# Splitting the layer norm's last step at the end of each phase: two row tiles stay with VectorE, two are finished by ScalarE

## The chip, the cores and the metric

The program runs on the 8 cores of one Trainium2 chip. Each core works on its own sequence, without talking to the others. The metric is the device time of one launch in microseconds, taken from the slowest core; a launch is timed several times and the median is given. All times below are microseconds (us) unless they are marked ns.

## The reference, cut to what matters

There are eight sequences of 512 rows and 128 channels, one for each core. The model is a chain of four attention layers and four feed-forward layers with a layer norm behind each of them:

```python
def _layernorm(x, axis=-1, eps=1e-05):
    m = jnp.mean(x, axis=axis, keepdims=True)
    v = jnp.var(x, axis=axis, keepdims=True)
    return (x - m) / jnp.sqrt(v + eps)

x = L0_attn_X
x = _layernorm(x + _L0_attn_ref(x, ...), axis=-1)
x = _layernorm(x + _L0_ffn_ref(x, ...), axis=-1)
...
x = _layernorm(x + _L3_attn_ref(x, ...), axis=-1)
x = _layernorm(x + _L3_ffn_ref(x, ...), axis=-1)
return x
```

Layers 0, 1 and 3 have 16-head attention, layer 2 has attention with a single head. Layers 0, 2 and 3 have mixtures of experts, layer 1 a gated three-stage network. All of it is in float32.

## The kernel before, in words

**Phases.** Each of the eight layers is a phase of its own: a function that opens a block with one instruction list for each engine. The phases are a0, m0, a1, f1, a2, m2, a3 and m3, in that order. Their names stand in the labels of the semaphores; the trace drops the digit, so `a_rstd` is the tile `rstd` of whichever attention phase ran then, `m_rstd` that of a mixture and `f_rstd` that of f1. At a block's end each engine drains and raises a semaphore; when all five have done so, GpSimd releases them, and they start the next block. So the engine that finishes its list last sets when the next phase begins.

**Between phases** the activations live in `x_sb`, 128 partitions by four row tiles of 128 channels (NT = 4, 512 rows). Each phase begins with four TensorE transposes of `x_sb` and, besides these, ScalarE's copy of a piece of the weights.

**The end of a phase** is the layer norm, in the same order in all eight:

- VectorE takes `bn_stats` of each row tile and `bn_aggr` of each (mean and variance into `mean_var`), and writes variance + eps into `var_eps` (`layer_norm_variance`, lines 58 to 63), which raises `var_ready`.
- GpSimd waits for `var_ready` and raises `var_eps` to the power -0.5 in one instruction on 128x4 elements (line 552 in the 16-head phases, and its like in the others), which writes `rstd` and raises `rstd_ready`. This is the root in what follows.
- VectorE waits for `rstd_ready` and then writes all four row tiles of `x_sb`, each in one instruction that subtracts the mean and multiplies by `rstd` (line 675 in the 16-head phases, 1987 in a2, `norm_rows`, lines 815 to 819, in the feed-forward phases). The rows come from SBUF in the four attention phases (the tile `y`, which in the 16-head phases is a part of `qk_rot`), and from four PSUM banks in the four feed-forward phases.
- TensorE meanwhile runs some 18 matmuls on zeros (`keep_clock_up`, line 73) into a bank that nobody reads, so that it does not idle. In m3 it has none.
- ScalarE has nothing left to do by then and stands at the block's end.

**The last phase** has a store behind the norm. SyncE waits for the count of written tiles, `x_written`, and issues one DMA for each tile (lines 1443 to 1446); then it waits for all four to land.

**SyncE at a phase's start** clears the semaphores of the phase before, one instruction each (line 44; 29 of them in a1), before it issues that phase's transfers.

Of the kernel before, what the change touches and what calls it, by code (L numbers as in the profile page):

```python
# [7 lines left out]
ACT = mybir.ActivationFunctionType  # L8
ALU = mybir.AluOpType
# [66 lines left out]
def attention_phase(nc, semaphores, name, x_sb, cats, params, const, causal, alibi, pre_norm, residual, prefetch,  # L76
# [8 lines left out]
    with ctx:  # L85
# [3 lines left out]
        def sem(label):  # L89
            return semaphores.new(f"{name}_{label}")  # L90
# [120 lines left out]
        var_ready, rstd_ready = sem("var_ready"), sem("rstd_ready")  # L211
        projection_read = rest_halves if rope else rest_rotated
        block = ctx.enter_context(nc.Block())

# [223 lines left out]
        def _(act):  # L438
# [68 lines left out]
            nc.scalar.activation(headsT[:, :], banks[:, HT_BANK, :], ACT.Copy).then_inc(hT_ready, 1)  # L507
            if next_table:
                nc.scalar.preload_act_table(next_table)

        @block.gpsimd
        def _(pool):
# [42 lines left out]
        def _(dve):  # L555
# [114 lines left out]
                V.tensor_tensor(y[:, t, :], banks[:, Y_BANKS[t], 0:D], x_plus_bias[:, t, :], ALU.add)  # L670
            dve.drain()
            layer_norm_statistics(nc, dve, y, stats, mean_var, var_eps, var_ready)
            dve.wait_ge(rstd_ready, 1)
            for t in range(NT):
                V.tensor_scalar(x_sb[:, t, :], y[:, t, :], mean_var[:, t, 0:1], rstd[:, t:t + 1], ALU.subtract, ALU.mult)
            dve.drain()


# [151 lines left out]
def experts0_phase(nc, semaphores, x_sb, weights, const, small, I):  # L830
# [5 lines left out]
    with ctx:  # L836
# [6 lines left out]
        def sem(label):  # L843
            return semaphores.new(f"m0_{label}")
# [46 lines left out]
        hid_hi, hid_lo, hid_used = sem("hid_hi"), sem("hid_lo"), sem("hid_used")  # L891
        acc_ready, y_psum = sem("acc_ready"), sem("y_psum")
        var_ready, rstd_ready, x_written = sem("var_ready"), sem("rstd_ready"), sem("x_written")
        block = ctx.enter_context(nc.Block())


# [80 lines left out]
        def _(act):  # L977
# [22 lines left out]
            def hi_part(k):  # L1000
                act.wait_ge(gated_done, k + 1)
                if k >= HRING:
                    act.wait_ge(hid_used, k - HRING + 1)
                nc.scalar.activation(hid[k % HRING][0][:, :], up[k % RING][:, :], ACT.Copy).then_inc(hid_hi, 1)  # L1004
# [33 lines left out]
                    split_hi(k + 7)  # L1038
            nc.scalar.preload_act_table(ACT.Exp)
            hi_part(UNITS0 - 1)  # L1040

        @block.gpsimd
        def _(pool):
# [18 lines left out]
        def _(dve):  # L1062
# [67 lines left out]
            dve.wait_ge(rstd_ready, 1)  # L1130
            norm_rows(nc, dve, rows, x_sb, mean_var, rstd, x_written)
            dve.drain()


def experts2_phase(nc, semaphores, x_sb, weights, const, small, I):
# [5 lines left out]
    with ctx:  # L1141
# [6 lines left out]
        def sem(label):  # L1148
            return semaphores.new(f"m2_{label}")
# [36 lines left out]
        hid_lo, hid_lo_pool = sem("hid_lo"), sem("hid_lo_pool")  # L1186
        out_psum, acc_ready, y_psum = sem("out_psum"), sem("acc_ready"), sem("y_psum")
        var_ready, rstd_ready, x_written = sem("var_ready"), sem("rstd_ready"), sem("x_written")
        block = ctx.enter_context(nc.Block())

        @block.sync
# [69 lines left out]
        def _(act):  # L1261
# [31 lines left out]
            for u in range(1, UNITS2):  # L1293
                hi_part(u)
            nc.scalar.preload_act_table(ACT.Exp)

        @block.gpsimd
        def _(pool):
# [14 lines left out]
        def _(dve):  # L1313
# [46 lines left out]
            dve.wait_ge(rstd_ready, 1)  # L1360
            norm_rows(nc, dve, rows, x_sb, mean_var, rstd, x_written)
            dve.drain()


def experts3_phase(nc, semaphores, x_sb, weights, const, small, I, out, stored):
# [4 lines left out]
    with ctx:  # L1370
# [6 lines left out]
        def sem(label):  # L1377
            return semaphores.new(f"m3_{label}")
# [37 lines left out]
        c_psum, c_ready, base_psum, base_read = sem("c_psum"), sem("c_ready"), sem("base_psum"), sem("base_read")  # L1416
        acc_ready, y_psum = sem("acc_ready"), sem("y_psum")
        var_ready, rstd_ready, x_written = sem("var_ready"), sem("rstd_ready"), sem("x_written")
        block = ctx.enter_context(nc.Block())


# [98 lines left out]
        def _(act):  # L1520
# [24 lines left out]
            for k in range(UNITS):  # L1545
# [17 lines left out]
                if k > 10 and i == 3:  # L1563
                    rows_of(e - 1)
            rows_of(E8 - 1)

        @block.gpsimd
        def _(pool):
# [16 lines left out]
        def _(dve):  # L1585
# [62 lines left out]
            dve.wait_ge(rstd_ready, 1)  # L1648
            norm_rows(nc, dve, rows, x_sb, mean_var, rstd, x_written)


def ffn1_phase(nc, semaphores, x_sb, weights, const, small, I):
# [5 lines left out]
    with ctx:  # L1658
# [9 lines left out]
        def sem(label):  # L1668
            return semaphores.new(f"f1_{label}")
# [24 lines left out]
        gelu_done, last_done = sem("gelu_done"), sem("last_done")  # L1694
        out_psum, acc_ready, y_psum = sem("out_psum"), sem("acc_ready"), sem("y_psum")
        var_ready, rstd_ready, x_written = sem("var_ready"), sem("rstd_ready"), sem("x_written")
        block = ctx.enter_context(nc.Block())
        EVERY = (slice(None), slice(None))

# [45 lines left out]
        def _(act):  # L1745
# [40 lines left out]
            nc.scalar.preload_act_table(ACT.Exp)  # L1786

        @block.gpsimd
        def _(pool):
# [9 lines left out]
        def _(dve):  # L1799
# [32 lines left out]
            dve.wait_ge(rstd_ready, 1)  # L1832
            norm_rows(nc, dve, rows, x_sb, mean_var, rstd, x_written)
            dve.drain()


def attention2_phase(nc, semaphores, x_sb, const, small, prefetch):
# [5 lines left out]
    with ctx:  # L1843
# [6 lines left out]
        def sem(label):  # L1850
            return semaphores.new(f"a2_{label}")
# [28 lines left out]
        var_ready, rstd_ready = sem("var_ready"), sem("rstd_ready")  # L1880
        block = ctx.enter_context(nc.Block())

        @block.sync
# [50 lines left out]
        @block.scalar  # L1934
        def _(act):
            def copy(dst, src):
                return nc.scalar.activation(dst, src, ACT.Copy)

            act.wait_ge(xT_psum, 1)
            copy(xT[:, :], x_bank[:, :]).then_inc(xT_ready, 1)  # L1940
            act.wait_ge(v_psum, 1)
            copy(v[:, :, :], v_bank[:, :].rearrange("p (t c) -> p t c", t=NT)).then_inc(v_ready, 1)
            for i, t in enumerate(ORDER):
                act.wait_ge(shift_ready, i + 1)
                nc.scalar.activation(probs[t][:, 0:(t + 1) * P], s_bank[t][:, 0:(t + 1) * P], ACT.Exp, bias=shift[:, t:t + 1],
                                     scale=SCALE, accum_out=sums[:, t:t + 1]).then_inc(probs_ready, 1)
            for t in ORDER:
                if t not in TURNED_BY_DVE:
                    turn_out(act, copy, t, pT_by_act)

        @block.gpsimd
        def _(pool):
# [6 lines left out]
        def _(dve):  # L1959
# [25 lines left out]
            dve.wait_ge(rstd_ready, 1)  # L1985
            for t in range(NT):
                V.tensor_scalar(x_sb[:, t, :], y[:, t, :], mean_var[:, t, 0:1], rstd[:, t:t + 1], ALU.subtract, ALU.mult)
            dve.drain()


# [201 lines left out]
```

## Time and profile before

| | us |
|---|---|
| three timed runs, median | 480.68 |
| lowest and highest of the three | 479.4 and 481.18 |
| the profiled execution, its own time | 480.89 |
| its span on the slowest core (core 6) | 479.0 |
| spans of the eight cores in it | 474.1 to 479.0 |

The span runs from the first to the last instruction on the slowest core; 1.89 of the profiled execution's time lie outside it. Rows below are of core 6 unless their title says otherwise. In a row of the timeline the first number is the start, counted from the span's start, and the second the time from there to the end of the last instruction of the group; xN is how many instructions it merges, and the bracket holds the idle time before them and what ended it. PE is TensorE, PEld its weight loads, DVE VectorE, ACT ScalarE, POOL GpSimd, SPq the queue of SyncE.

### The profile page before, as it was taken

The page shows a single profiled execution, that of the slowest core. Times are in us where ns is not written, and L with a number is a line of the kernel's source. Part 1 is how long each engine was busy: PE and PEld are TensorE (multiplying, and loading weights), DVE is VectorE, ACT ScalarE, POOL GpSimd, SP SyncE. Part 2 cuts the span into 40 slices and gives each one's busy share as a digit, 9 for nine tenths or more (in the row PEclk, how much of TensorE's full clock was granted, in tenths as well). Part 3 has the DMA queues.
Part 4 walks back from the last instruction along what each step waited for, and adds up shares of the span by engine and source line. Part 5 has one row for each costly group of instructions (what it writes and reads, how often), then busy time and mean ns, then how long its engine had stood idle before and what let it go on. Part 6 is the DMA issues. An engine that isn't in the chain of part 4 may idle for free. (4 is left out here: it accounts for less than half of the span.)

```text
span 479.0 us, 8728 instructions; the slowest of 8 cores (474.1 to 479.0 us)
## 1 busy us (share of the span) xinstructions
PE 428.8 (90%) x2286; PEld 276.2 (58%) x2301; DVE 293.1 (61%) x637; ACT 265.4 (55%) x499; POOL 163.7 (34%) x209
## 2 busy tenths in 40 slices
PE   7899999896999979899889989888889998879992
PEld 2664553453666637766547754564577754546761
DVE  6587771459699846666254214666667724656675
ACT  1477667286666615766647430373376762846670
POOL 4300002159699402023414301073224351755300
PEclk9999999999799989999999999999999999999996
DMA  7436910000000008350000002000648100000000
GB/s 217 146 71 194 316 48 1 1 1 1 1 1 0 3 0 263 97 213 2 2 1 1 1 2 82 0 2 0 212 112 293 68 2 2 1 1 0 3 0 22
DMA packets 17206, 28.53 MB, mean 60 GB/s; under 512 B 2660, under 2 KB 14448, under 8 KB 16520
## 3 DMA queue, kind: packets, MB, share of 16 engines
q1 hardware_dynamic: 16724, 27.26, 17.8%
q10 hardware_dynamic: 436, 0.73, 0.6%
q8 instruction: 21, 0.34, 0.3%
q14 instruction: 25, 0.20, 0.2%
HBM read 15.92 MB, written 0.26 MB: 34 GB/s over the span
## 5 line engine op out<-in xcount | busy, mean ns | idle before, releaser
L647 DVE TENSOR_REDUCE a_maxima<-a_banks 128x1 f32<-128x512 f32 (+1 forms) x160 | 95.9, 633 | 35.5 <-PE a_banks L326 25.2
L502 ACT ACTIVATE a_probs<-a_banks 128x512 f32<-128x512 f32 (+2 forms) x160 | 82.2, 564 | 34.1 <-PE a_banks L346 32.0
L323 PE MATMUL a_banks<-a_k_maskT,a_qT 128*128 128x512 f32 (+1 forms) x160 | 68.4, 432 | 0.0
L346 PE MATMUL a_banks<-a_q_shiftT,a_k_maskT 128*128 128x512 f32 (+1 forms) x192 | 65.2, 377 | 3.2 <-ACT a_q_shiftT L496 3.0
L548 POOL TENSOR_SCALAR_AFFINE_SELECT a_probs<-a_probs 128x128 f32<-128x128 f32 (+1 forms) x84 | 27.5, 332 | 65.6 <-ACT a_probs L502 64.3
L323 PEld LDWEIGHTS a_banks<-a_k_maskT,a_qT 128*128 128x128 f32 x160 | 30.4, 190 | 22.7 <-issue 21.5
L364 PE MATMUL a_banks<-a_probs,v_heads 128*32 128x512 f32 (+3 forms) x384 | 39.0, 496 | 0.0
L346 PEld LDWEIGHTS a_banks<-a_q_shiftT,a_k_maskT 128*128 128x128 f32 x192 | 34.3, 190 | 8.1 <-issue 6.4
L73 PE MATMUL a_banks<-zeros 128*128 128x512 bf16 x132 | 34.2, 401 | 1.2 <-PEq L2115 0.8
L1054 POOL TENSOR_TENSOR m_up<-m_gate,m_up 128x512 f32<-128x512 f32 x21 | 29.6, 1414 | 7.9 <-ACT m_gate L1034 7.7
L1636 DVE TENSOR_TENSOR m_hid_lo<-m_hid_bank,m_hid_hi 128x512 fp32r<-128x512 f32 x32 | 21.6, 687 | 17.1 <-ACT m_hid_hi L1529 15.9
L1548 ACT ACTIVATE m_hid_bank<-m_hid_bank,m_b_sb 128x512 f32<-128x512 f32 x32 | 21.2, 664 | 14.8 <-PE m_hid_bank L739 14.7
L1046 POOL TENSOR_TENSOR m_w_lo<-weights,m_w_hi 128x384 fp32r<-128x384 f32 x20 | 25.8, 1297 | 9.9 <-ACT m_w_hi L981 9.9
L737 PE MATMUL m_out_bank<-m_hid_hi,m_w_hi 128*128 128x512 f32 x59 | 24.6, 416 | 3.6 <-DVE m_hid_lo L1087 1.8
L1004 ACT ACTIVATE m_hid_hi<-m_up 128x512 fp32r<-128x512 f32 x22 | 13.9, 631 | 19.4 <-PE m_out_bank L739 14.6
L738 PE MATMUL m_out_bank<-m_hid_lo,m_w_hi 128*128 128x512 f32 x59 | 23.7, 401 | 0.0
L739 PE MATMUL m_out_bank<-m_hid_hi,m_w_lo 128*128 128x512 f32 x59 | 23.6, 399 | 0.0
L326 PE MATMUL a_banks<-mask_qk_sb,ident_b_sb 128*128 128x128 f32 (+1 forms) x96 | 23.2, 242 | 0.0
L1087 DVE TENSOR_TENSOR m_hid_lo<-m_up,m_hid_hi 128x512 fp32r<-128x512 f32 x22 | 22.4, 1030 | 0.9 <-ACT m_hid_hi L1004 0.9
L73 PEld LDWEIGHTS a_banks<-zeros 128*128 128x128 bf16 x137 | 13.6, 102 | 15.9 <-issue 5.3
L1579 POOL TENSOR_TENSOR m_w_lo<-weights,m_w_hi 128x512 fp32r<-128x512 f32 x15 | 20.0, 1339 | 7.5 <-ACT m_w_hi L1522 5.8
L633 DVE RECIPROCAL a_r_sum<-a_banks 128x16 f32<-128x16 f32 x12 | 3.1, 256 | 28.4 <-PE a_banks L264 28.4
(360 smaller groups left out, 940.4 us busy)
## 6 DMA issues: line engine op xcount, KB each, us to landing
a_k_maskT<-zeros SPq DMA_DIRECT2D x9, 1024.0 KB, 8.1
weights<-in_m_w SPq DMA_DIRECT2D x1, 4224.0 KB, 16.8
weights<-in_m_w SPq DMA_DIRECT2D x2, 2048.0 KB, 12.5
a_k_maskT<-a_kT SPq DMA_DIRECT2D x36, 64.0 KB, 2.0
weights<-in_f_h SPq DMA_DIRECT2D x2, 1024.0 KB, 8.4
weights<-in_m_w SPq DMA_DIRECT2D x1, 960.0 KB, 4.6
a_tables<-in_rope ACTq DMA_DIRECT2D x1, 512.0 KB
a_tables<-in_rope SPq DMA_DIRECT2D x1, 512.0 KB, 4.0
```

Of the source, the lines that this page charges most:

```text
L73: nc.tensor.matmul(bank, const["zeros"][:, 0:P], const["zeros"][:, :], start=True, stop=True)
L323: m = nc.tensor.matmul(out, qT[g][:, t * P:(t + 1) * P], k_maskT[g][:, j:j + heads, 0:k_len[t]], start=True, stop=not on_pe)
L346: m = nc.tensor.matmul(bank, k_maskT[g][:, j, kt * P:(kt + 1) * P], q_shiftT[pair % 2][:, S - lens[kt]:S], start=True, stop=not masked_on_ ...
L364: m = nc.tensor.matmul(banks[R * j:R * j + R, ACC, S - lens[kt]:S], v_heads[:, kt, g * HG + j, :], probs[:, n % RING, at:at + lens[kt]], s ...
L502: nc.scalar.activation(probs[:, n % RING, 0:width], banks[:, st_bank[n], 0:width], ACT.Exp, scale=exp_scale).then_inc(exp_done, 1)
L548: nc.gpsimd.affine_select(first, first, pattern=[[0, len(at)], [1, P]], compare_op=ALU.is_ge, fill=0.0, base=0, channel_multiplier=-1).the ...
L647: m = V.tensor_reduce(maxima[pair % 2][:, t, blocks[0][1] % 2:blocks[-1][1] % 2 + 1], bank[:, 0:len(blocks) * k_len[t]].rearrange("p (j k) ...
L737: nc.tensor.matmul(out, wh[at_w], xh[at_x], start=start, stop=False)
L738: nc.tensor.matmul(out, wh[at_w], xl[at_x], start=False, stop=False)
L739: return nc.tensor.matmul(out, wl[at_w], xh[at_x], start=False, stop=stop)
L1046: nc.gpsimd.tensor_tensor(w_parts[1][:, k % WRING, :], raw[:, k, :], w_parts[0][:, k % WRING, :], ALU.subtract).then_inc(w_lo_pool, 1)
L1054: nc.gpsimd.tensor_tensor(up[k % RING][:, :], gate[k % RING][:, :], up[k % RING][:, :], ALU.mult).then_inc(gated_done, 1)
```

## The change

`norm_rows` works on two kinds of tiles now. Tiles 2 and 3 (`BY_ACT`) have their mean subtracted by VectorE ahead of its wait for the root, one instruction each, into `x_sb`, each raising `centred`. Tiles 0 and 1 (`BY_DVE`) are done behind the wait as before. ScalarE waits for the root and for `centred` and multiplies tiles 2 and 3 in place with a copy whose scale is a column of `rstd` (`scale_rows`), then drains. All eight phases call the two functions, the attention phases too, which had the loop written out. Each phase has two or three semaphores more. The store of m3 takes tiles 0 and 1 as VectorE finishes them and tiles 2 and 3 as ScalarE does, in that order.

```diff
-def norm_rows(nc, dve, rows, x_sb, mean_var, rstd, written):
-
-    for t in range(NT):
+BY_DVE, BY_ACT = (0, 1), (2, 3)
+
+
+def norm_rows(nc, dve, rows, x_sb, mean_var, rstd, rstd_ready, centred, written):
+
+    for t in BY_ACT:
+        nc.vector.tensor_scalar(x_sb[:, t, :], rows[t], mean_var[:, t, 0:1], None, ALU.subtract).then_inc(centred, 1)
+    dve.wait_ge(rstd_ready, 1)
+    for t in BY_DVE:
         nc.vector.tensor_scalar(x_sb[:, t, :], rows[t], mean_var[:, t, 0:1], rstd[:, t:t + 1],
                                 ALU.subtract, ALU.mult).then_inc(written, 1)
+
+
+def scale_rows(nc, act, x_sb, rstd, rstd_ready, centred, written):
+    act.wait_ge(rstd_ready, 1)
+    for i, t in enumerate(BY_ACT):
+        act.wait_ge(centred, i + 1)
+        nc.scalar.activation(x_sb[:, t, :], x_sb[:, t, :], ACT.Copy, scale=rstd[:, t:t + 1]).then_inc(written, 1)
...
@@ (the end of ScalarE's list, in each phase)
+            scale_rows(nc, act, x_sb, rstd, rstd_ready, centred, act_scaled)
+            act.drain()
...
@@ (VectorE in the 16-head phases and, with the same lines, in a2)
-            dve.wait_ge(rstd_ready, 1)
-            for t in range(NT):
-                V.tensor_scalar(x_sb[:, t, :], y[:, t, :], mean_var[:, t, 0:1], rstd[:, t:t + 1], ALU.subtract, ALU.mult)
+            norm_rows(nc, dve, [y[:, t, :] for t in range(NT)], x_sb, mean_var, rstd, rstd_ready, centred, x_written)
             dve.drain()
...
@@ (the store in m3)
-            for t in range(NT):
-                sp.wait_ge(x_written, t + 1)
-                sp.dma_start(rows[:, t, :], x_sb[:, t, :]).then_inc(stored, 16)
+            for by, tiles in ((x_written, BY_DVE), (act_scaled, BY_ACT)):
+                for i, t in enumerate(tiles):
+                    sp.wait_ge(by, i + 1)
+                    sp.dma_start(rows[:, t, :], x_sb[:, t, :]).then_inc(stored, 16)
```

What stands on the engines is shown at the end of phase a3; the other seven ends are alike. VectorE before, from the row sums (`a_qk_rot` is where `y` lies) to the first instruction of m3 (line 1601):

```order
L670 TENSOR_TENSOR a_qk_rot<-a_banks,a_x_plus_bias 128x128 x4
L54 BN_STATS a_stats<-a_qk_rot 128x6 x4
L61 BN_AGGR a_mean_var<-a_stats 128x2 x4
L63 TENSOR_SCALAR a_var_eps<-a_mean_var 128x4
L675 TENSOR_SCALAR x_sb<-a_qk_rot,a_mean_var,a_rstd 128x128 x4
L85 UNCONDITIONAL_BRANCH
L1584 UNCONDITIONAL_BRANCH
L1601 TENSOR_TENSOR m_w_lo<-weights,m_w_hi 128x512
```

The same stretch of VectorE with the change; its lines lie a little further down in the file:

```order
L673 TENSOR_TENSOR a_qk_rot<-a_banks,a_x_plus_bias 128x128 x4
L54 BN_STATS a_stats<-a_qk_rot 128x6 x4
L61 BN_AGGR a_mean_var<-a_stats 128x2 x4
L63 TENSOR_SCALAR a_var_eps<-a_mean_var 128x4
L822 TENSOR_SCALAR x_sb<-a_qk_rot,a_mean_var 128x128 x2
L825 TENSOR_SCALAR x_sb<-a_qk_rot,a_mean_var,a_rstd 128x128 x2
L85 UNCONDITIONAL_BRANCH
L1606 UNCONDITIONAL_BRANCH
L1623 TENSOR_TENSOR m_w_lo<-weights,m_w_hi 128x512
```

Four instructions that read `a_rstd` have become two that do not, ahead of the wait, and two that do. ScalarE before, from the last copy of a head group's output to the first instruction of m3 (line 1522):

```order
L488 ACTIVATE a_outT<-a_banks 128x512
L507 ACTIVATE a_qk_tmp<-a_banks 128x512
L85 UNCONDITIONAL_BRANCH
L1519 UNCONDITIONAL_BRANCH
L1522 ACTIVATE m_w_hi<-weights 128x512
```

ScalarE at the same place with the change:

```order
L489 ACTIVATE a_outT<-a_banks 128x512
L508 ACTIVATE a_qk_tmp<-a_banks 128x512
L833 ACTIVATE x_sb<-x_sb,a_rstd 128x128 x2
L85 UNCONDITIONAL_BRANCH
L1539 UNCONDITIONAL_BRANCH
L1542 ACTIVATE m_w_hi<-weights 128x512
```

Two activations have been put in ahead of the block's end, behind which ScalarE's first instruction of the next phase stands as it did.

## Rows read from the trace of the kernel before

**Rows 1.** The page's chain that ended last, as shares of the span by engine.
```profile
PE 9%; DVE 3%; issue 2%; ACT 1%; DVEq 1%; POOLq 0%; ACTq 0%
```

**Rows 2.** Timeline, end of a3 and first weight load of m3.
```profile
401.76 2.32 PE L73 MATMUL a_banks<-zeros 128*128 128x512 bf16 x10
...
402.08 0.17 DVE L63 TENSOR_SCALAR a_var_eps<-a_mean_var 128x4 f32<-128x4 f32 x1
402.39 1.02 POOL L552 TENSOR_TENSOR a_rstd<-a_var_eps,neg_half 128x4 f32<-128x4 f32 x1 [7.07 <-DVE a_var_eps L63]
403.52 1.11 DVE L675 TENSOR_SCALAR x_sb<-a_qk_rot,a_mean_var,a_rstd 128x128 f32<-128x128 f32 x4 [1.27 <-POOL a_rstd L552]
404.97 0.20 PEld L1489 LDWEIGHTS m_misc<-ident_sb,x_sb 128*128 128x128 f32 x2 [1.38 <-issue]
```

**Rows 3.** Timeline, end of m2 and first weight load of a3.
```profile
332.32 4.05 PE L73 MATMUL m_out_bank<-zeros 128*128 128x512 bf16 x17
...
334.00 1.01 POOL L1310 TENSOR_TENSOR m_rstd<-m_var_eps,neg_half 128x4 f32<-128x4 f32 x1 [5.56 <-DVE m_var_eps L63]
...
336.83 0.42 PEld L264 LDWEIGHTS a_banks<-ident_sb,x_sb 128*128 128x128 f32 x4 [0.96 <-issue]
```

**Rows 4.** Timeline, end of a2 and first weight load of m2.
```profile
304.39 4.48 PE L73 MATMUL a_pT_bank<-zeros 128*128 128x512 bf16 x19
...
309.43 0.42 PEld L1198 LDWEIGHTS m_misc<-ident_sb,x_sb 128*128 128x128 f32 x4 [1.05 <-issue]
```

**Rows 5.** Timeline, end of m0, first weight load and first transfers of a1.
```profile
171.69 5.23 PE L73 MATMUL m_c_bank<-zeros 128*128 128x512 bf16 x17 [0.22 <-issue]
...
174.62 0.72 DVE L818 TENSOR_SCALAR x_sb<-m_u_bank,m_mean_var,m_rstd 128x128 f32<-128x128 f32 x2
...
177.19 0.42 PEld L264 LDWEIGHTS a_banks<-ident_sb,x_sb 128*128 128x128 f32 x4 [0.77 <-issue]
...
178.84 2.85 SPq L240 DMA_DIRECT2D a_k_maskT<-zeros  x3
```

**Rows 6.** TensorE in that stretch, core 0, then core 6: window, length, busy (matmuls), granted clock.
```profile
169.00:172.50 3.50, 3.45 (x18) 1.00 0.00 0
...
171.00:174.50 3.50, 3.28 (x11) 0.51 0.00 0
```

**Rows 7.** Timeline, SyncE's four stores at the end of m3.
```profile
475.74 1.77 SPq L1445 DMA_DIRECT2D out<-x_sb  x4
```

**Rows 8.** Groups of ScalarE by line and form: total busy us, mean ns of one.
```profile
L455 ACT ACTIVATE a_k_maskT<-a_banks,head_mask_sb 128x512 fp32r<-128x512 f32 x12 | 7.6, 681 | 4.4 <-PE a_banks L263 4.4
L460 ACT ACTIVATE a_qT<-a_banks 128x512 fp32r<-128x512 f32 x9 | 5.3, 592 | 0.0
L451 ACT ACTIVATE q_cat<-a_qk_rot 128x128 fp32r<-128x128 f32 x3 | 0.9, 310 | 11.1 <-DVE a_qk_rot L612 7.7 <-DVE a_qk_rot L619 3.3
L1937 ACT ACTIVATE a_probsT<-a_pT_bank 128x128 f32<-128x128 f32 x1 | 0.3, 277 | 0.2 <-PE a_pT_bank L1919 0.2
```

**Rows 9.** Timeline of m0, GpSimd handing a tile to ScalarE.
```profile
112.17 1.44 POOL L1046 TENSOR_TENSOR m_w_lo<-weights,m_w_hi 128x384 fp32r<-128x384 f32 x1
...
113.57 1.71 POOL L1054 TENSOR_TENSOR m_up<-m_gate,m_up 128x512 f32<-128x512 f32 x1
...
115.38 0.63 ACT L1004 ACTIVATE m_hid_hi<-m_up 128x512 fp32r<-128x512 f32 x1 [3.31 <-POOL m_up L1054]
115.91 0.61 ACT L1034 ACTIVATE m_gate<-m_gate 128x512 f32<-128x512 f32 x1
```

**Rows 10.** Timeline of m2, VectorE and GpSimd on SBUF, apart and at once.
```profile
310.88 0.43 DVE L1333 CAST m_xT_hi<-m_xT 128x512 fp32r<-128x512 f32 x1 [0.26 <-ACT m_xT L1274]
...
311.34 1.00 POOL L1301 TENSOR_TENSOR m_w_lo<-weights,m_w_hi 128x384 fp32r<-128x384 f32 x1 [3.47 <-ACT m_w_hi L1263]
...
319.97 1.29 POOL L1305 TENSOR_TENSOR m_gated<-m_silu,m_gated 128x512 f32<-128x512 f32 x1 [0.42 <-ACT m_gated L1287]
...
320.39 1.16 DVE L1343 CAST m_coefT_hi<-m_coefT 8x512 fp32r<-8x512 f32 x1 [1.89 <-ACT m_coefT L1290]
```

More of the change, by code:

```diff
@@ L210, in attention_phase @@
         residual_ready = sem("residual_ready")
-        var_ready, rstd_ready = sem("var_ready"), sem("rstd_ready")
+        var_ready, rstd_ready, x_written = sem("var_ready"), sem("rstd_ready"), sem("x_written")
+        centred, act_scaled = sem("centred"), sem("act_scaled")
         projection_read = rest_halves if rope else rest_rotated
@@ L893, in experts0_phase @@
         var_ready, rstd_ready, x_written = sem("var_ready"), sem("rstd_ready"), sem("x_written")
+        centred, act_scaled = sem("centred"), sem("act_scaled")
         block = ctx.enter_context(nc.Block())
@@ L1040, in _ @@
             hi_part(UNITS0 - 1)
+            scale_rows(nc, act, x_sb, rstd, rstd_ready, centred, act_scaled)
+            act.drain()
         @block.gpsimd
@@ L1129, in _ @@
             layer_norm_variance(nc, dve, stats, mean_var, var_eps, var_ready)
-            dve.wait_ge(rstd_ready, 1)
-            norm_rows(nc, dve, rows, x_sb, mean_var, rstd, x_written)
+            norm_rows(nc, dve, rows, x_sb, mean_var, rstd, rstd_ready, centred, x_written)
             dve.drain()
@@ L1188, in experts2_phase @@
         var_ready, rstd_ready, x_written = sem("var_ready"), sem("rstd_ready"), sem("x_written")
+        centred, act_scaled = sem("centred"), sem("act_scaled")
         block = ctx.enter_context(nc.Block())
@@ L1295, in _ @@
             nc.scalar.preload_act_table(ACT.Exp)
+            scale_rows(nc, act, x_sb, rstd, rstd_ready, centred, act_scaled)
+            act.drain()
         @block.gpsimd
@@ L1359, in _ @@
             layer_norm_variance(nc, dve, stats, mean_var, var_eps, var_ready)
-            dve.wait_ge(rstd_ready, 1)
-            norm_rows(nc, dve, rows, x_sb, mean_var, rstd, x_written)
+            norm_rows(nc, dve, rows, x_sb, mean_var, rstd, rstd_ready, centred, x_written)
             dve.drain()
@@ L1418, in experts3_phase @@
         var_ready, rstd_ready, x_written = sem("var_ready"), sem("rstd_ready"), sem("x_written")
+        centred, act_scaled = sem("centred"), sem("act_scaled")
         block = ctx.enter_context(nc.Block())
@@ L1565, in _ @@
             rows_of(E8 - 1)
+            scale_rows(nc, act, x_sb, rstd, rstd_ready, centred, act_scaled)
+            act.drain()
         @block.gpsimd
@@ L1647, in _ @@
             layer_norm_variance(nc, dve, stats, mean_var, var_eps, var_ready)
-            dve.wait_ge(rstd_ready, 1)
-            norm_rows(nc, dve, rows, x_sb, mean_var, rstd, x_written)
+            norm_rows(nc, dve, rows, x_sb, mean_var, rstd, rstd_ready, centred, x_written)
 def ffn1_phase(nc, semaphores, x_sb, weights, const, small, I):
@@ L1696, in ffn1_phase @@
         var_ready, rstd_ready, x_written = sem("var_ready"), sem("rstd_ready"), sem("x_written")
+        centred, act_scaled = sem("centred"), sem("act_scaled")
         block = ctx.enter_context(nc.Block())
@@ L1786, in _ @@
             nc.scalar.preload_act_table(ACT.Exp)
+            scale_rows(nc, act, x_sb, rstd, rstd_ready, centred, act_scaled)
+            act.drain()
         @block.gpsimd
@@ L1831, in _ @@
             layer_norm_variance(nc, dve, stats, mean_var, var_eps, var_ready)
-            dve.wait_ge(rstd_ready, 1)
-            norm_rows(nc, dve, rows, x_sb, mean_var, rstd, x_written)
+            norm_rows(nc, dve, rows, x_sb, mean_var, rstd, rstd_ready, centred, x_written)
             dve.drain()
@@ L1879, in attention2_phase @@
         pT_by_dve, pT_by_act, out_psum = sem("pT_by_dve"), sem("pT_by_act"), sem("out_psum")
-        var_ready, rstd_ready = sem("var_ready"), sem("rstd_ready")
+        var_ready, rstd_ready, x_written = sem("var_ready"), sem("rstd_ready"), sem("x_written")
+        centred, act_scaled = sem("centred"), sem("act_scaled")
         block = ctx.enter_context(nc.Block())
@@ L1949, in _ @@
                     turn_out(act, copy, t, pT_by_act)
+            scale_rows(nc, act, x_sb, rstd, rstd_ready, centred, act_scaled)
+            act.drain()
         @block.gpsimd
@@ L1984, in _ @@
             layer_norm_statistics(nc, dve, y, stats, mean_var, var_eps, var_ready)
-            dve.wait_ge(rstd_ready, 1)
-            for t in range(NT):
-                V.tensor_scalar(x_sb[:, t, :], y[:, t, :], mean_var[:, t, 0:1], rstd[:, t:t + 1], ALU.subtract, ALU.mult)
+            norm_rows(nc, dve, [y[:, t, :] for t in range(NT)], x_sb, mean_var, rstd, rstd_ready, centred, x_written)
             dve.drain()
```

## The prediction, made before the changed kernel was run

> **What bounds the kernel now.** I read the page's chain of work first, and got little from it: it follows the work back through the last phase only, TensorE with 9% of the span and VectorE with 3% [rows 1], so it says nothing about the seven ends before. The end of a phase has to be read in the timeline instead. In a3 [rows 2] VectorE has `var_eps` at 402.08 + 0.17 = 402.25, GpSimd's root runs from 402.39 to 403.41, VectorE's four tiles from 403.52 to 404.63, and TensorE's first weight load of m3 starts at 404.97. VectorE stands still for 1.27 while the root runs, and behind the root there are 0.11 of hand-over, 1.11 of tiles, and 0.34 from VectorE's end to the next phase. The reader should look for one more row there: TensorE's matmuls on zeros. They end at 401.76 + 2.32 = 404.08, 0.55 before VectorE. A block ends with its slowest engine, so VectorE ends this phase, but anything that takes more than 0.55 off it would be cut short by TensorE.
>
> How short is told by the other ends. In m2 the zeros end at 332.32 + 4.05 = 336.37, and the next phase begins at 336.83 [rows 3]. In a2 they end at 304.39 + 4.48 = 308.87, and the next phase begins at 309.43 [rows 4]. What TensorE's end costs when it is the last can be read in m0 [rows 5]: there VectorE is done at 174.62 + 0.72 = 175.34, the zeros end only at 171.69 + 5.23 = 176.92, and a1 begins at 177.19, 0.27 behind TensorE and 1.85 behind VectorE. On the slowest core VectorE does not end m0 at all. The cause is TensorE's clock: in 3.5 us core 0 runs 18 of these matmuls at a granted clock of 1.00, core 6 only 11 at 0.51, which is 2.4 against 1.2 GHz for about all of that stretch [rows 6].
>
> **The change, part by part.** *The two subtractions ahead of the wait.* They are VectorE's own, they start when `var_eps` is done, and they need no `rstd`. Four tiles from SBUF take 1.11 [rows 2]; two of them take half, some 0.6, so they are done by 402.25 + 0.6 = 402.85, and the root ends at 403.41. They lie under the root and cost nothing, unless GpSimd and VectorE get in each other's way (below). If they did not fit, ScalarE's second tile would be late by the excess.
>
> *The two tiles left to VectorE.* Behind the root: 0.11 + 0.6 = 0.7 with rows from SBUF. VectorE no longer ends the phase.
>
> *The two tiles of ScalarE.* No row shows a copy of 128x128 from SBUF with a column as scale. A 128x128 copy from SBUF takes 0.31, one from PSUM 0.28; with a scale column a 128x512 copy takes 681 ns against 592, so the column adds 0.09 [rows 8]. I take 0.31 + 0.09 = 0.40 for one. Two in a row overlap: ScalarE's instruction at 115.91 starts 0.53 behind one that lasts 0.63, so 0.1 is saved, and the pair lasts 0.30 + 0.40 = 0.70. The hand-over from GpSimd is 115.38 - (113.57 + 1.71) = 0.10 with one wait [rows 9]; here two waits stand in line, for the root and for `centred`, and I take 0.15. So ScalarE ends 0.85 behind the root, a little behind VectorE, and it is ScalarE that now ends an attention phase. The block's end behind it I take as 0.34, as behind VectorE. Next phase: 0.85 + 0.34 = 1.19 behind the root, where it was 404.97 - 403.41 = 1.56. That is 0.37 less. Bounds: at the short end (0.10 of hand-over and 0.28 for each tile, overlapped by 0.1) ScalarE ends at 0.56, VectorE at 0.7 and TensorE at 0.67 + 0.27 - 0.34 = 0.60 by the same measure, so the most is about 0.5; at the long end (0.20, and no overlap) ScalarE ends at 1.0 and 0.2 is left.
>
> *GpSimd's root with VectorE beside it.* Until now VectorE stood still during the root, so no row has the pair. Elsewhere the two do stop each other: a cast of SBUF rows takes VectorE 0.43 with GpSimd at rest, but one that starts at 320.39, with GpSimd busy from 319.97 to 321.26, takes 1.16 and ends 0.29 behind GpSimd [rows 10]. The other way round, GpSimd's 128x384 subtraction takes 1.00 when it comes first [rows 10] and 1.44 in m0's rush, where VectorE works on SBUF too [rows 9]. For the subtractions of an attention phase that gives two ends. If they have to wait for the root, they end some 0.1 and 0.35 behind it and VectorE's other two by 0.86: as late as ScalarE, so the 0.37 stands. If the root has to wait for them, it starts up to 402.85 - 402.39 = 0.46 late, and nothing is left of the 0.37. Nearest is the first: the root is issued while the first subtraction is still running, and then one short instruction, not a long one, stands ahead of it. I take a delay of 0.05 and 0.32 for each attention phase. In the feed-forward phases the rows come from PSUM, so I count no delay there.
>
> The Trainium skill, "Advanced Engine Details and Errata", section Mode Summary, says that VectorE's second SBUF port is shared with GpSimd and that GpSimd's instructions and VectorE's two-port ones block each other. The cast above agrees with it, 1.16 against 0.43. By that rule a subtraction from SBUF may hold up the root, which is the first rival below.
>
> *What TensorE leaves of it.* In a0, a1 and a3 the zeros end early enough, as in [rows 2], and 0.32 counts in full: 0.96. In a2 the zeros end at 308.87, so the next phase cannot begin before 309.14, 0.29 less than now [rows 4]. In f1 and m2 the shape is that of [rows 3]: ScalarE would be done 0.85 behind the root, at 335.01 + 0.85 = 335.86, but the zeros end at 336.37 and the next phase begins at 336.64 at the earliest, 0.19 less than now, for the two 0.38. In m0 the slowest core gains nothing [rows 5]; a core whose clock stayed up there would gain as in m2.
>
> *The store of m3.* The four stores are issued in 1.77, 0.44 apart, and two of VectorE's tiles take 0.72 [rows 5], so a tile is ready every 0.36 or less: SyncE's own issue sets the pace [rows 7]. Tile 0 is written when it was, and ScalarE's tile 2 is ready before the third issue, 0.88 behind the first. Gain nothing, loss nothing.
>
> *The semaphores.* Two or three more are cleared at a phase's start. In a1 SyncE's first transfer starts 1.65 behind the first weight load [rows 5], after 29 clears, so it moves by 2 x 0.057 = 0.11. Those transfers fill rows that TensorE reads a good part of the phase later; I take nothing, and at most 0.3 for three phases.
>
> **Sum.** 0.96 + 0.29 + 0.38 = 1.63. From the profiled execution's 480.89 that leaves 479.26. It lies 0.21 above the median of the runs shown, 480.68, so on the median I predict 480.68 - 1.63 = 479.05, rounded 479.1, or 0.34% less. A measurement of this kernel can tell about 0.5%, 2.4 us, from no change (three runs lay 0.37% apart). So this is a real gain under that bound.
>
> **The rivals.** *The root waits for the subtractions.* In four attention phases the gain goes; f1 and m2 keep 0.38: 480.68 - 0.38 = 480.3. For it speaks GpSimd's 1.44 [rows 9]; against it, that each subtraction is far shorter than what stood in GpSimd's way there.
>
> *TensorE's clock falls elsewhere.* The low stretch in m0 costs the slowest core 177.19 - (175.34 + 0.34) = 1.5. Everything behind the first phase's end now comes earlier, so the stretch may miss this end, and the kernel gains these 1.5 and no more from it: 477.6. Or, on the other side, it may hit other ends as well. Each such end then begins 1.5 later than now, losing also the 0.2 to 0.3 predicted for it: about 1.7 each. One leaves 480.8; from two on it decides, with 479.1 + 2 x 1.7 = 482.5, slower than before, and three give 484.2. Against it: in this execution only m0's end was hit on the slowest core.
>
> *The change doesn't do what it says*, because ScalarE's two tiles are slower than taken or find the block's end later: at 0.2 for each of a0, a1, a2 and a3 and 0.38 for the rest, 480.68 - 1.18 = 479.5, not to be told from the forecast.
>
> *TensorE is not the limit I take it for.* If its modelled ends were late by 0.3, f1, m2 and a2 would gain 0.6, 0.6 and 0.37: 480.68 - (4 x 0.37 + 1.2) = 478.0.
>
> **How the numbers follow.** The forecast with its slow variant gets 0.67, the root that waits 0.13, the clock that misses m0 0.09, the clock that hits further ends 0.06, TensorE's looser limit 0.05. The likeliest one's own range is 478.3 (0.5 for each of three phases, 0.29, 0.38 and a little of the spread) to 480.0. The range reaches to 477.6 and to 480.8, the clock's two cases with one end. Faster by over 0.5% (under 478.3): the clock that misses, the looser limit, and a part of the forecast's low end, 0.2. Slower by over 0.5% (over 483.1): from three hit ends, 0.04 with what I have not thought of. The rest, 0.76, is within 0.5%.
>
> **What would show it.** In the profile after: two subtractions in the root's shadow; the root still about 1.02 long and 0.14 behind `var_eps`; ScalarE's two copies 0.40 each, ending 0.85 behind the root; the next phase 1.2 behind the root in a0, a1 and a3, 1.28 in a2, 1.63 in f1 and m2, and behind TensorE in m0 on a core with a low clock there; the four stores 0.44 apart as before. The prediction is wrong if the root grows or starts late, if ScalarE's copies are far from 0.40, or if the low clock moves on the slowest core.

## The result: 0.6% slower, with the phase ends near the forecast

The changed kernel took 482.65 us (median of six executions, 481.26 to 483.53), the kernel before 480.10 beside it (six, 479.03 to 481.18): a ratio of 1.0057, 95% interval 1.0037 to 1.0078. The forecast was 479.1, with 480.8 as the upper end of its range. On some chips of the experiments most executions had cores at a lower granted clock for over 100 us, whatever the kernel; such executions are left out of the times below and such cores, with their die, out of the average spans, and where too few executions were left, these spans stand in place of a time.

I read the spans of the cores first, since they say that this is not one delay for all. Each row is a core, its span and its mean granted TensorE clock.

```profile
core 0: 477.2 us, clock 0.972
core 1: 472.5 us, clock 0.986
core 2: 477.6 us, clock 0.972
core 3: 474.4 us, clock 0.986
core 4: 479.8 us, clock 0.969
core 5: 472.5 us, clock 0.989
core 6: 480.5 us, clock 0.972
core 7: 481.6 us, clock 0.969
```

Cores 1 and 5 are at 472.5, 1.6 below the fastest core of the profile before (474.1). Five cores are at 477 to 482, and all of those have a clock of 0.972 or less, where the lowest of before was 0.980.

**The end of a phase.** This is the timeline of a3's end on the slowest core, 7, the counterpart of [rows 2] (start, length, engine, line, operation).

```profile
400.30 3.40 PE L73 MATMUL a_banks<-zeros 128*128 128x512 bf16 x15
...
401.69 0.17 DVE L63 TENSOR_SCALAR a_var_eps<-a_mean_var 128x4 f32<-128x4 f32 x1
401.77 0.48 DVE L822 TENSOR_SCALAR x_sb<-a_qk_rot,a_mean_var 128x128 f32<-128x128 f32 x2
402.01 1.11 POOL L555 TENSOR_TENSOR a_rstd<-a_var_eps,neg_half 128x4 f32<-128x4 f32 x1 [7.07 <-DVE a_var_eps L63]
403.23 0.60 DVE L825 TENSOR_SCALAR x_sb<-a_qk_rot,a_mean_var,a_rstd 128x128 f32<-128x128 f32 x2 [0.98 <-POOL a_rstd L555]
403.27 0.69 ACT L833 ACTIVATE x_sb<-x_sb,a_rstd 128x128 f32<-128x128 f32 x2 [4.73 <-POOL a_rstd L555]
404.30 0.42 PEld L1509 LDWEIGHTS m_misc<-ident_sb,x_sb 128*128 128x128 f32 x4 [1.09 <-issue]
```

The two subtractions lie under the root. The root ends at 403.12, ScalarE's pair at 403.96, 0.84 behind it, and m3 begins 1.18 behind it, where it was 1.56 [rows 2]. The root itself has become 1.11 long, from 1.02. From the end of `var_eps` to the first weight load it is 404.30 - 401.86 = 2.44 us, and was 2.72: a gain of 0.28.

m2's end, on the same core, answers to [rows 3], and m0's to [rows 5].

```profile
332.12 4.05 PE L73 MATMUL m_out_bank<-zeros 128*128 128x512 bf16 x18
...
333.80 1.01 POOL L1329 TENSOR_TENSOR m_rstd<-m_var_eps,neg_half 128x4 f32<-128x4 f32 x1 [5.56 <-DVE m_var_eps L63]
...
336.44 0.42 PEld L265 LDWEIGHTS a_banks<-ident_sb,x_sb 128*128 128x128 f32 x4 [0.76 <-issue]
```

```profile
172.03 5.53 PE L73 MATMUL m_c_bank<-zeros 128*128 128x512 bf16 x18
...
173.50 1.01 POOL L1076 TENSOR_TENSOR m_rstd<-m_var_eps,neg_half 128x4 f32<-128x4 f32 x1 [8.70 <-DVE m_var_eps L63]
...
177.83 0.42 PEld L265 LDWEIGHTS a_banks<-ident_sb,x_sb 128*128 128x128 f32 x4 [0.77 <-issue]
```

In m2 the zeros end at 336.17, the next phase begins 0.27 behind them and 1.63 behind the root (1.82 before). In m0 the zeros run at the low clock, as on the slowest core before, and end at 177.56; a1 begins 0.27 behind them and 3.32 behind the root, whatever VectorE and ScalarE gain.

**Where the time went.** I then cut each core's span at the ends of the roots. The columns are the slowest core before, the slowest after, and one of the two fastest after (us):

| from | before, core 6 | after, core 7 | after, core 1 |
|---|---|---|---|
| start to a0's root | 91.75 | 92.09 | 89.94 |
| a0's root to m0's | 82.11 | 82.42 | 80.74 |
| m0's root to a1's | 71.72 | 71.68 | 70.06 |
| a1's root to a3's | 157.83 | 156.94 | 156.90 |
| a3's root to m3's | 71.73 | 74.57 | 71.01 |
| m3's root to the end | 3.86 | 3.88 | 3.88 |
| sum | 479.00 | 481.58 | 472.53 |

Between the two slowest cores the fifth row loses 2.84, and the others together gain 0.26. Of the two cores after, m3 takes 3.6 us longer on core 7 than on core 1, with the same instructions. From a3's root to m3's it is now 74.6 to 74.7 on five cores and 71.0 to 71.2 on three; before it was 71.5 to 72.1 on seven and 75.0 on one. (A smaller loss is in m2: on cores 0 and 2 the clock falls there for 3.4 us, which it did on no core before, and from a2's root to m2's they take 27.1 where the others take 26.8.) Two windows of TensorE in m3 show why (window, length, busy time and matmuls of PE, the same of weight loads, VectorE, ScalarE and GpSimd, then the granted clock). First core 7, then core 5.

```profile
425.10:427.50 2.40, 0.23 (x1) 0.02 (x1) 1.30 (x2) 0.80 (x2) 0.06 (x1) 1.00 0.00 0
427.50:437.70 10.20, 10.19 (x22) 5.70 (x23) 4.52 (x7) 3.03 (x5) 3.72 (x4) 0.50 0.00 0
```

```profile
419.50:421.90 2.40, 0.22 (x1) 0.03 (x1) 1.30 (x2) 0.79 (x2) 0.03 (x1) 1.00 0.00 0
421.90:432.00 10.10, 9.33 (x35) 5.54 (x36) 5.34 (x9) 5.39 (x9) 3.74 (x4) 1.00 0.00 1
```

TensorE stands still for 2.2 us on both. On core 5 it goes on at 2.4 GHz and does 35 matmuls in 10.1 us; on core 7 the clock falls to 1.2 GHz as the work resumes and stays there for 10.2 us, in which TensorE is busy throughout and does 22. Such a stretch, in which the granted clock is 0.50, is called a fall in what follows. What it waited for is in the timeline of core 7 (the brackets hold the wait and what ended it):

```profile
424.94 0.40 PE L740 MATMUL m_out_bank<-m_hid_hi,m_w_lo 128*128 128x512 f32 x1
427.51 0.96 PE L73 MATMUL m_c_bank<-zeros 128*128 128x512 bf16 x2 [2.18 <-DVE m_misc L1662]
428.41 0.79 PE L1505 MATMUL m_c_bank<-m_coefT_hi,m_pick 8*128 8x512 f32 x1
```

It is the first coefficient rows, which need the bank that VectorE reads into `misc`. The wait is there before the change too, with the same length. Before, the clock fell behind it for 10.2 us on core 2 and for 3.4 us on cores 0, 3 and 4, and not on the rest, the slowest core among them. These are two windows of core 2 of the kernel before, the second from the start of its fall:

```profile
421.80:424.20 2.40, 0.23 (x2) 0.13 (x2) 1.30 (x2) 0.56 (x2) 0.00 (x0) 1.00 0.00 0
424.70:434.90 10.20, 10.20 (x23) 6.17 (x23) 4.75 (x7) 3.28 (x6) 3.71 (x4) 0.50 0.00 0
```

This was in the trace when I predicted, in a stretch and on a core that I did not look at.

### The profile page after: what moved, and what is told of

Same layout as the page of the kernel before. It is cut to its first block and busy times, and to the rows that moved or that the text cites. A ratio compares the mean times of both kernels' runs of the same rounds, so it can differ in the third digit from the quotient of the medians.

```text
span 481.6 us, 8809 instructions; the slowest of 8 cores (472.5 to 481.6 us)
## 1 busy us (share of the span) xinstructions
PE 434.7 (90%) x2301; PEld 279.3 (58%) x2301; DVE 291.3 (60%) x637; ACT 271.0 (56%) x515; POOL 163.9 (34%) x209
## 5 line engine op out<-in xcount | busy, mean ns | idle before, releaser
L73 PE MATMUL a_banks<-zeros 128*128 128x512 bf16 x137 | 35.3, 402 | 0.9 <-PEq L2139 0.8
```

What stands on the lines that cost most here:

```text
L73: nc.tensor.matmul(bank, const["zeros"][:, 0:P], const["zeros"][:, :], start=True, stop=True)
```

## The experiments

**Theory 1:** the phase ends gain what was forecast, and the loss is the fall behind m3's wait, which comes or not by when the wait comes; the change has moved that by 1.2 to 1.5 us against m0's root. **Rival 2:** the change's own work lowers the clock. **Rival 3:** the loss is m0's end.

### 1 and 2: the wait in m3 covered, with and without the change

A wait is covered here by giving TensorE products of zeros to do in it.

```
                 if k >= HT3:
                     second(k - HT3)
+                if k == 10:
+                    wait_hi(pe, 7)
+                    pe.wait_ge(lo_ready, 8)
+                    keep_clock_up(nc, hid_bank[3][:, :], const, 10)
                 if k >= 10 and (k % HT3 == 2 or k == 11):
```

> The changed kernel with ten more products of zeros on TensorE in the 2.19 us in which it waits in the middle of m3 (ahead of the first coefficient rows, into a bank that is free by then); nothing else differs. Theory 1 (the phase ends gain what was forecast, and the loss is a fall of TensorE's clock behind that wait, which the earlier arrival brought about on five cores): with the wait covered the granted clock stays at 1.00 through m3 on all eight cores, a3's root to m3's root takes 71.0 us everywhere (now 74.6 on five cores), and the median falls by 3.5 us to about 479.1 (478.4 to 479.8). Rival 2 (the change's own work lowers the clock, whatever TensorE does in that wait): m3 stays at about 74.6 on about five cores, and the time at 482.6. Rival 3 (the loss is the fall at m0's end, which five cores have now and four had before): m3 recovers or not, but the time stays above 481.5.

> The kernel before with the same ten products of zeros in the same wait. Theory 1: the falls that it has in m3 too (three cores of 3.4 us, one of 10.2 us in its profile) go, its slowest core of the profile had none, so the time moves by 0 to -0.5 us, to 479.6 to 480.1; the changed kernel with the cover is then 0.5 to 1.6 us below it, which is what the phase ends are worth once the clock is out of it. Rival 2: the same for this kernel, but the changed one with the cover stays above it by 2.5 us. Rival 3: as theory 1 for this kernel, and the changed one 1.5 us or more above it.

Measured against the kernel before: the changed kernel with the cover 0.9958 (0.9928 to 0.9989), its five executions at 477.73 to 481.17, median 478.43; the kernel before with the cover 0.9980 (0.9964 to 0.9995), median 479.56 of seven. So the 0.6% loss turns into a gain of 0.4%, of which 0.2% is the cover's own. The two intervals overlap, so these times alone do not tell the other 0.2%, the change's, from nothing; the spans below do. Core 0 of the changed kernel with the cover, in the same two windows, behind m0's low clock as core 7 was:

```profile
423.30:425.70 2.40, 2.33 (x11) 0.90 (x10) 1.30 (x2) 0.84 (x2) 0.08 (x1) 1.00 0.00 0
425.70:435.90 10.20, 9.50 (x36) 5.70 (x36) 5.49 (x9) 5.38 (x9) 3.75 (x4) 1.00 0.00 1
```

From a3's root to m3's root it is 70.96 to 71.24 on all eight cores (theory 1 said 71.0), and 71.3 to 71.6 on six cores of the kernel before with the cover. Rivals 2 and 3 had the time at 481.5 or above: both are out. The spans average 474.16 with the change (52 cores) and 475.73 without (72), 1.57 apart.

### 3 and 4: four products of zeros ahead of m3, with and without the change

```
+            keep_clock_up(nc, c_bank[:, :], const, 4)
             for t in range(NT):
                 m = nc.tensor.transpose(misc[:, t * P:(t + 1) * P], x_sb[:, t, :], ident[:, :])
```

> The changed kernel with four products of zeros on TensorE ahead of m3's first transposes: pure delay of 0.86 us of all that follows from x, the wait in the middle left as it is. Theory 1: the wait then comes at about the time at which it came on the undisturbed cores of the kernel before, the long falls in m3 go from most cores, a3's root to m3's root is about 71.9 on them, and in spite of the added work the time falls from 482.65 to about 480.7 (480.0 to 481.5). Rival 2: the falls stay and the time rises by 0.86 to 483.5. Rival 3: 483.0 to 483.6.

> The kernel before with the same four products of zeros ahead of m3's first transposes, a delay of 0.86 us and nothing of the change. Theory 1: the clock in m3 follows the shift here too: the cores without a fall at m0's end, which fell for 3.4 us, now fall for longer (a3's root to m3's root about 75.5 on them), without anything of the change in the kernel; the others keep the clock or fall briefly. The time rises by 0.9 to 2.5 us, to 481.0 to 482.6. Rival 2: the falls are as before (3.4 us on some three cores, one long), every m3 is 0.86 longer, time 480.9. Rival 3: as rival 2.

This adds 0.86 us of work and nothing else. The changed kernel became faster with it: 0.9977 of the kernel before (0.9949 to 1.0005), where it had been 1.0057; five executions at 478.69 to 481.04. Their median, 479.42, is lower than the 480.0 to 481.5 that I expected. The kernel before became slower by about twice what was added: 1.0034 (1.0019 to 1.0049), 482.39 to 482.84. Here are core 0 of the changed kernel with the delay, and core 3 of the kernel before with it.

```profile
426.20:428.60 2.40, 0.04 (x1) 0.13 (x2) 1.30 (x2) 0.61 (x2) 0.00 (x0) 1.00 0.00 0
428.60:438.80 10.20, 9.38 (x35) 5.65 (x35) 5.61 (x9) 5.38 (x9) 3.74 (x4) 1.00 0.00 1
```

```profile
422.60:424.80 2.20, 0.52 (x2) 0.13 (x2) 1.30 (x2) 0.07 (x1) 0.00 (x0) 0.98 0.00 0
424.80:434.90 10.10, 10.10 (x23) 6.17 (x23) 4.75 (x7) 3.03 (x5) 3.71 (x4) 0.50 0.00 0
```

The first keeps its clock and the second, which has nothing of the change in it, has the full fall. The falls sort by one thing more, whether the core also had one at m0's end (which moves all that follows by 1.5 to 1.7 us). For every profiled execution without a cover, these are the falls behind m3's wait, for the cores that had no low clock of over 100 us:

| kernel | cores with a fall at m0's end | cores without |
|---|---|---|
| before | none on 4 of 4 | 10.2 us on 1, 3.4 on 3 |
| before, 0.86 later (run 4) | 3.4 on 3 of 3 | 10.2 on 4, 3.4 on 1 |
| feed-forward ends alone (run 8) | none on 2 of 2 | 6.8 on 1, 3.4 on 1 |
| attention ends alone (run 7) | 10.2 on 3, 6.8 on 2, none on 1 | 3.4 on 1, none on 1 |
| changed | 10.2 on 5 of 5 | none on 3 of 3 |
| changed, again (run 12) | 10.2 on 3 of 3 | 6.8 on 1, none on 4 |
| changed, 0.86 later (run 3) | none on 3 of 3 | 6.8 on 1 |

By pure shift the falls come and go in either kernel, and in the changed one a shift moves them from one group of cores to the other. That the added products themselves hold the clock up, or bring it down, does not explain this: the same four took the falls of 10.2 us away in one kernel and brought them in the other. Before the change the group that was late already, by m0, was the one spared in m3; after it the cores of this group lose twice, and the slowest core is one of them. That is why the slowest core lost 2.6 us while the fastest gained 1.6.

### 5 and 6: m0's long wait covered as well

```
                 if k == LAG:
-                    keep_clock_up(nc, out_bank[:, :], const, 12)
+                    keep_clock_up(nc, out_bank[:, :], const, 30)
```

> The changed kernel with the cover in m3 of the first experiment, and with eighteen more products of zeros (30 for 12) ahead of m0's longest wait, 4.31 us long, behind which every core of every profile so far had its clock fall for 3.4 to 10.2 us. Theory 1 (what the clock does behind such a wait sets how long the slowest core takes, and the phase ends are a clean gain beside it): these falls go, a0's root to m0's root is 79.2 to 80.1 us on all cores (now 80.1 to 82.9, by the length of the fall), the slowest core loses 2 to 3 us, and the time comes to about 476 (474.8 to 477.2). Rival 2: the time stays at 478.4 or above.

> The kernel before with the same two covers, nothing of the change. Theory 1: it gains as much from the covers in m0, to about 477.8 (476.5 to 478.8); the changed kernel with both covers is 1.4 to 1.8 us below it, the sum of the phase ends, as the falls that remain (at m0's end) strike both alike. Rival 2: the changed one with covers is no faster than this one.

There is one time of the changed kernel with both covers, 476.20, and none of the other, so no ratio. The falls in the middle of m0 were gone from all 16 cores: a0's root to m0's is 78.6 to 78.7 us, and 79.0 to 79.2 without the change. The spans average 471.8 (36 cores) against 472.8 (32): 1.0 apart, short of the 1.4 that I expected at least. In the two profiles five of eight cores of the changed kernel had a fall at m0's end and two of the other: so the falls that remain do not strike both alike, and three cores in eight at 1.7 us make the missing 0.6. That is an account from one profile each; runs 9 and 10 test it.

### 7 and 8: the change in the attention phases alone, in the feed-forward phases alone

```
-            norm_rows(nc, dve, rows, x_sb, mean_var, rstd, rstd_ready, centred, x_written)
+            norm_rows_whole(nc, dve, rows, x_sb, mean_var, rstd, rstd_ready, x_written)
```

`norm_rows_whole` is the loop of before, behind the wait for the root; the phases that have it lose `scale_rows` too.

> The change in the four attention phases alone; the four feed-forward phases end as before; no cover anywhere. Theory 1: the attention phases bring most of the shift (some 0.4 us each, 1.2 us of it between m0's end and m3's wait, against 1.4 in the changed kernel), so the long falls in m3 come as in the changed kernel, on the cores with a fall at m0's end, and the time is 481.5 to 483 in spite of ends that are 1.6 us shorter. Rival 2 (the change's work in the feed-forward phases, m3's own among them, brings the falls): no more falls than before, time 478.5 to 479.5.

> The change in the four feed-forward phases alone; the attention phases end as before. Theory 1: the wait in m3 comes only 0.1 to 0.3 us earlier than before, so the clock in m3 does what it did before (falls of 3.4 us or none, one long one in eight at most), and the time is 479.6 to 480.6 by the two or three ends of 0.1 to 0.2 us. Rival 2: long falls on about five cores, time 482 to 483.5.

The attention ends alone are slower: one time, 482.82, and the slowest core of a die is at 479.5 on average (8 dies), against 477.8 in the kernel before (73 dies of all its executions beside the experiments). With the feed-forward ends alone it is 477.5 (8 dies), and there is no time. That goes the way of theory 1 in both, though the time that it gave for run 8 is not measured, and the fall of 6.8 us there is longer than the 3.4 that I named. m3's own new work is not in run 7, and the falls are.

### 9 and 10: a third cover, at m0's end

```
+                if k == UNITS0 + LAG - 1:
+                    pe.wait_ge(c_ready, KINDS)
+                    keep_clock_up(nc, c_bank[0][:, :], const, 4)
                 if k >= LAG:
                     second(k - LAG)
+            keep_clock_up(nc, c_bank[0][:, :], const, 4)
             pe.wait_ge(acc_ready, 1)
...
-            pe.wait_ge(c_ready, KINDS)
             keep_clock_up(nc, c_bank[0][:, :], const, 18)
```

The wait for `c_ready` frees the bank that the zeros are written to, and so moves ahead with them. Runs 9 and 10 have the covers of runs 5 and 6 too.

> The changed kernel with the covers of m0's and m3's long waits, and with a third one at m0's end: four products of zeros ahead of the last unit's second product and four behind it, in the two waits of 0.94 us there, behind which about half of the cores still had a fall of 3.4 us that ran through the phase end. Theory 1: no fall is left up to m3's end but at most one of 3.4 us in m2, a0's root to m0's root is 78.7 us and m0's root to a1's root 70.0 us on every core (71.7 with that fall), so the slowest core loses another 1.6 us against the kernel with two covers: about 474 to 475, some 1.3% below the kernel before. Rival 2: the eight products lengthen m0 by what they take, 1.7 us, since they stand ahead of the last product: no faster than with two covers.

> The kernel before with the same three covers and nothing of the change. Theory 1: with the clock up alike in both, what is left between the two is the ends of the phases: this one is 1.4 to 1.9 us slower than the changed kernel with three covers, at about 475.5 to 477, which is the sum that the prediction worked out and that the plain kernels did not show. Rival 2: the two are the same within 0.5 us, so that the ends bring less than the roots' distances say.

There is no time of either here. The spans average 470.9 (40 cores) and 472.6 (28): 1.7 apart, where the prediction's sum was 1.63. Between a0's root and m3's it is 376.6 us on a core without any fall before the last microseconds of m3 with the change, and 378.3 without it (core 0 of run 11, below, and of run 10). m0 did not become longer, 78.65 us from a0's root to m0's, so the added products stood in a wait, and rival 2 of each run is out.

### 11 and 12: three covers again, and the changed kernel again

> The changed kernel with three covers once more, beside the plain changed kernel. Theory 1: about 474 to 475, some 1.3% below the kernel before and 1.7% below the plain changed one; its cores lie at 470 to 473. Rival 2: no faster than 476.

> The changed kernel as it is, once more, on another day. Theory 1: where the wait in m3 falls in the long run of the clock does not hang on the chip: again long falls on half of the cores or more (those with a fall at m0's end), cores at 472.5 and at 477 to 482 us, the slowest near 481, median 482 to 483.5. Rival 2: the falls were that chip's, and the time is about 479.

The changed kernel with three covers took 474.31, 474.37 and 474.61: 0.9882 of the kernel before (0.9855 to 0.9909), which is the version to keep. The changed kernel as it is took 481.44 to 483.62 on the same chip in eight executions, 1.0047 (1.0026 to 1.0067), so rival 2 is out here too. In its profile three cores have a fall of 10.2 us in m3, all of them with a fall at m0's end, and one without has 6.8; I had expected long falls on half of the cores or more. The page of run 11, which is of its slowest core, has no slice with a low clock but the last (two other cores still have a fall of 3.4 us in m2), where the page of the changed kernel had three places more: the middle of m0, its end, and m3. The first row is that of the changed kernel, the second that of run 11; each digit is a fortieth of the span, in tenths.

```profile
PEclk9999999998799989999999999999999999978997
```

```profile
PEclk9999999999999999999999999999999999999998
```

## Why the prediction was wrong, step by step

**What bounds a phase end** was read rightly in the main. The block does end with its slowest engine, and in a2, m2 and m0 TensorE's zeros are the limit, with the next phase 0.27 behind them. In f1 it is 0.27 behind them on two cores and 0.36 on six; what holds those six is not shown.

**ScalarE's two tiles.** Taken at 0.40 each, 0.70 the pair and 0.85 behind the root; measured as below, and 0.84 behind it on every core.

```profile
L833 ACT ACTIVATE x_sb<-x_sb,a_rstd 128x128 f32<-128x128 f32 x8 | 2.8, 394 | 18.4 <-POOL a_rstd L555 12.9 <-POOL a_rstd L1982 5.5
```

**The root beside VectorE.** Taken 0.05 late; it starts as before and is 0.09 to 0.10 longer instead, in the attention phases alone, where the subtracted rows are in SBUF. Three groups of GpSimd show it (mean ns before the last bar): the root of the 16-head phases in the kernel before, the same with the change, and m2's with the change, whose subtracted rows are in PSUM and which took 1007 before too.

```profile
L552 POOL TENSOR_TENSOR a_rstd<-a_var_eps,neg_half 128x4 f32<-128x4 f32 x3 | 3.1, 1024 | 22.2 <-DVE a_var_eps L63 22.2
```

```profile
L555 POOL TENSOR_TENSOR a_rstd<-a_var_eps,neg_half 128x4 f32<-128x4 f32 x3 | 3.4, 1121 | 22.2 <-DVE a_var_eps L63 22.2
...
L1329 POOL TENSOR_TENSOR m_rstd<-m_var_eps,neg_half 128x4 f32<-128x4 f32 x1 | 1.0, 1007 | 5.6 <-DVE m_var_eps L63 5.6
```

So a3 gained 0.28, not 0.32, and the rival of a root that waits for the subtractions is out. The Trainium skill, "Advanced Engine Details and Errata", section Mode Summary, has GpSimd's instructions and VectorE's two-port ones interfere over the second SBUF port, which they share. The rows are in line with it, 1.121 against 1.024 us; in which mode the subtractions ran, no row shows.

**The other terms.** Behind the root the next phase came after 1.17 to 1.18 us in a0, a1 and a3 (said: 1.2), 1.19 in a2 (said: 1.28; the zeros end there when they were to, but the root ends later), 1.63 or 1.72 in f1 and 1.63 to 1.64 in m2 (said: 1.63). m3's four stores are issued in 1.77 as in [rows 7], also with their new order:

```profile
478.30 1.77 SPq L1465 DMA_DIRECT2D out<-x_sb  x4
```

From `var_eps` to the next phase, on the slowest core before and the slowest after, the ends gain 0.28 or 0.29 in each attention phase, 0.12 in f1, 0.20 in m2 and nothing in m0: 1.46, where the sum said 1.63. The 1.6 to 1.7 between the kernels with covers has 0.20 in m0 too, where the zeros then run at the full clock on every core and which the sum had at nothing; so that it meets 1.63 is in part luck.

**m0.** The slowest core gained nothing there, as said; in this profile five cores had the low clock at m0's end, before four.

**The step that failed** is the rival of TensorE's clock. It was seen that a shift of all that follows can move a low stretch, but it was looked for at phase ends alone, at 1.5 each, and given 0.06 because "in this execution only m0's end was hit on the slowest core". The slowest core was the wrong one to ask: a fall decides which core is the slowest, and the kernel before had falls in m3 on four cores that were not. At 74.6 against 71.0 one costs 3.6 us, more than twice the whole forecast gain, and it sits in the middle of a phase, behind a wait that the change does not touch. So the sum had at nothing what an earlier arrival does to TensorE's clock in the middle of a phase, and it cost the slowest core 2.84 us. The times that the rival gave, 482.5 for two hit ends, come near the measured 482.65 by accident: no further end was hit.

The Trainium skill, "TensorE: Matmul & The Clock Gate", section What's actually happening, says that the activity window behind the clock is free-running and is not reset when a kernel starts. The table of falls is in line with this: a shift of 0.86 us is enough to bring or remove them. Section HAM oscillation — how this bites in real kernels, of the same page of the Trainium skill, prices a fall at half the time at the low clock. By that the 10.2 us would cost 5.1, an estimate; measured from a3's root, core 7 is 3.5 us later than core 5 behind its fall. The 22 matmuls that take core 7 10.3 us take core 5 6.8 at the full clock (421.90 to 428.70): 6.03 of them busy, which is more than half, and 0.77 in one wait that core 7 does not have. A fall of 3.4 us would cost 1.7 by the same estimate, and cost 0.2 to 0.6 in m3 (71.96 to 72.07 before, against 71.5 to 71.7 on the cores without).

## What to carry to other kernels

Here a gain that shifted the rest of the program was only as safe as the waits behind it. Before summing such gains, list TensorE's waits (from 0.9 to 4.3 us here) on every core, not the slowest alone, with the granted clock behind each; where it fell on one core, the change can bring it to the others. Covering those waits with products of zeros in a free bank took the cores of the kernel before from 476.2 on average (292 of them) to 472.6 (28), 3.6 us, and the change another 1.7: of the 1.2% that the kept version gains, most is the covers'.

## What the runs showed that I had not expected

A wait of 2.2 us is followed by no fall, or by one of 3.4, 6.8 or 10.2 us, with the same instructions on either side, and in the longest TensorE is busy 10.19 of 10.20 us. Why one such fall ends after 3.4 us and another after 10.2 is not settled by these runs. Which group of cores has them, on the other hand, repeats: five of five and three of three of those with a fall at m0's end, in two profiles of the changed kernel.
